# Context keys transposed by DMA in a new order of pieces, and the causal mask added by VectorE inside the row maximum

## The diff under test

1. The three blocks of 512 context keys are no longer transposed by TensorE. GpSimd multiplies their rows by the norm's weight along the row (before, the weight was a scale for each partition behind the transpose), ScalarE copies the normed rows to 16 bits, VectorE makes the low half, and SyncE issues two DMA transposes for each block. The 65 leftover keys and the keys of x stay with TensorE.
2. The causal mask is not a matmul at the end of the last score chunk. VectorE adds it in PSUM in one instruction that also takes the maximum of those 128 columns; the columns behind them have a maximum of their own.
3. Context pieces come ahead of the keys of x and the leftover; both query pieces are made two groups ahead; context keys sit in a ring of 8 row blocks; rotation multiplies both swapped halves in one instruction instead of two.

```diff
-JOBS_AT = [[("out", 0), ("out", 1), ("piece", 1)],
-           [("piece", 2), ("piece", 3), ("piece", 4)],
-           [("piece", 5), ("q", 0), ("piece", 6)],
-           [("piece", 7), ("piece", 8)],
-           [("piece", 9), ("kq", 5), ("kq", 4)],
-           [("kq", 1), ("kq", 2), ("kq", 3), ("q", 1)],
-           [("out", 2), ("out", 3)],
-           [("piece", 0)]]
+JOBS_AT = [[("out", 0), ("out", 1), ("piece", 2), ("q", 0)],
+           [("piece", 3), ("piece", 4)],
+           [("piece", 5), ("k", 1), ("piece", 6)],
+           [("piece", 7), ("k", 2), ("out", 2)],
+           [("piece", 8), ("k", 3), ("piece", 9), ("q", 1)],
+           [("piece", 0), ("kq", 4), ("kq", 5)],
+           [("piece", 1)],
+           [("out", 3)]]
...
-POOL_AT = [["q00", "q01"], [(1,), "q10"], ["q11", (2, 3)], ["k", (4, 5)], [(6, 7), (8, 9)], [], [], [(0,)]]
+POOL_AT = [["q10", "q11"], [(2, 3)], [(4, 5)], [(6, 7)], [(8, 9), "k"], [(0,)], ["q00", "q01"], [(1,)]]
...
+            def turn_keys(s, g):
+                par = g % 2
+                sp.wait_ge(q_lo, halves_done(("k", s), g))
+                for t, rows in ((kT_h, kn_h), (kT_l, kn_l)):
+                    sp.dma_start_transpose(t[:, par, (s - 1) * BANK:s * BANK].rearrange("p (t n) -> p t n", n=P), rows[:, :])\
+                      .then_inc(turned_k, 16)
...
-                    if u in (3, 6) and not last:
-                        turn_queries(u // 3 - 1, g + 1)
+                    if u in (1, 6) and not last:
+                        turn_queries(u // 6, g + 1)
+                    if u in (3, 4, 5) and not last:
+                        turn_keys(u - 2, g + 1)
...
-                else:
-                    pe.wait_ge(pc_norm, pieces_done(PIECES.index(("ctx", 2 * s - 1)), g))
-                    for j in range(4):
-                        last = pe.transpose(PS[:, bank, j * P:(j + 1) * P], kr[:, 4 * (s - 1) + j, :], ident[:, :])
...
-                             (kT_h[:, par, k0:k0 + n], kT_l[:, par, k0:k0 + n]), True, c < CHUNKS - 1)
-                if c == CHUNKS - 1:
-                    last = mm(o[:, 0:P], identb[:, :], mask[:, :], start=False, stop=True)
+                             (kT_h[:, par, k0:k0 + n], kT_l[:, par, k0:k0 + n]), True, True)
...
+            def k_hi_part(s, g, par, bank=None):
+                act.wait_ge(pc_norm, pieces_done(PIECES.index(("ctx", 2 * s - 1)), g))
+                wait(act, turned_k, 32 * (3 * g + s - 1))
+                copy(kn_h[:, :], key_rows(s)).then_inc(q_hi, 1)
...
+            def k_lo_part(s, g, par, bank=None):
+                dve.wait_ge(q_hi, halves_done(("k", s), g))
+                dve.tensor_tensor(kn_l[:, :], key_rows(s), kn_h[:, :], ALU.subtract).then_inc(q_lo, 1)
...
-                dve.reduce_max(mx[:, c:c + 1], PS[:, c, 0:cols(u % LT, c)], AX_X).then_inc(mx_part, 1)
+                w = cols(u % LT, c)
+                if c < CHUNKS - 1:
+                    dve.reduce_max(mx[:, c:c + 1], PS[:, c, 0:w], AX_X).then_inc(mx_part, 1)
+                    return
+                dve.tensor_tensor_reduce(PS[:, c, 0:P], PS[:, c, 0:P], mask[:, :], 1.0, -3e38, ALU.add, ALU.max,
+                                         accum_out=mx[:, c:c + 1]).then_inc(mx_part, 1)
+                dve.reduce_max(mx[:, CHUNKS:CHUNKS + 1], PS[:, c, P:w], AX_X).then_inc(mx_part, 1)
...
+                if PIECES[ps[0]][0] == "ctx":
+                    pool.tensor_tensor(v, v, wrow[:, :].unsqueeze(1).broadcast_to([P, n, DH]), ALU.mult).then_inc(pool_step, 1)
...
-                step(pool.tensor_tensor(rot[:, 0, :, :], v, cs, ALU.mult))
-                pool.tensor_tensor(rot[:, 1, :, 0:64], v[:, :, 64:DH], sn[:, :, 0:64], ALU.mult)\
-                    .then_inc(pool_step, 1)
+                pool.tensor_tensor(rot[:, 0, :, :], v, cs, ALU.mult).then_inc(pool_step, 1)
                 steps[0] += 1
-                step(pool.tensor_tensor(rot[:, 1, :, 64:DH], v[:, :, 0:64], sn[:, :, 64:DH], ALU.mult))
+                step(pool.tensor_tensor(halves(rot[:, 1, :, :]), halves(v)[:, :, ::-1, :], halves(sn), ALU.mult))
```

More of the change, by code:

```diff
@@ L66 @@
 EPS_LN, EPS_RMS, EPS_Q, EPS_Z = 1e-5, 1e-6, 1e-5, 1e-6
-PIECES = ["q0", "q1", "self", "rem"] + [("ctx", i) for i in range((CT - 1) // 2)]
+PIECES = ["q0", "q1"] + [("ctx", i) for i in range((CT - 1) // 2)] + ["self", "rem"]
 NP = len(PIECES)
 STAGES = 4
-KQ_STEPS = 5
-JOBS_AT = [[("out", 0), ("out", 1), ("piece", 1)],
-           [("piece", 2), ("piece", 3), ("piece", 4)],
-           [("piece", 5), ("q", 0), ("piece", 6)],
-           [("piece", 7), ("piece", 8)],
-           [("piece", 9), ("kq", 5), ("kq", 4)],
-           [("kq", 1), ("kq", 2), ("kq", 3), ("q", 1)],
-           [("out", 2), ("out", 3)],
-           [("piece", 0)]]
@@ L82 @@
-JOB_LIST = [j for jobs in JOBS_AT for j in jobs]
-RING = [j for j in JOB_LIST if j[0] != "q"]
-PREP_SCALES = [(0,), (1,), (2,), (3,), (4, 5), (6, 7), (8, 9)]
-PREP_JOBS = [("piece", 0)] + [j for j in JOB_LIST if j[0] != "out"]
+KQ = [4, 5]
+HALVES = [("q", 0), ("k", 1), ("k", 2), ("k", 3), ("q", 1)]
+KR_RING = 8
+KR_SELF = KR_RING
+KR_REM = KR_SELF + LT
+JOBS_AT = [[("out", 0), ("out", 1), ("piece", 2), ("q", 0)],
[6 more added lines that the diff above has]
+           [("out", 3)]]
@@ new lines @@
+JOB_LIST = [j for jobs in JOBS_AT for j in jobs]
+NO_BANK = ("q", "k")
+RING = [j for j in JOB_LIST if j[0] not in NO_BANK]
+SCALES = [(0,), (1,), (2, 3), (4, 5), (6, 7), (8, 9)]
+NEXT = [("piece", 0), ("piece", 1)]
+PREP_JOBS = [("piece", 0), ("piece", 1), ("piece", 2), ("piece", 3), ("piece", 4), ("q", 0), ("piece", 5), ("k", 1),
+             ("piece", 6), ("piece", 7), ("k", 2), ("piece", 8), ("piece", 9), ("k", 3), ("q", 1), ("kq", 4), ("kq", 5)] + NEXT
+PREP_NORM = {("piece", 2): [(0,)], ("piece", 3): ["q00", "q01", (1,)], ("piece", 4): [(2, 3)], ("piece", 6): ["q10", (4, 5)],
+             ("piece", 7): ["q11"], ("piece", 8): [(6, 7)], ("k", 3): [(8, 9), "k"]}
@@ L96 @@
+POOL_AHEAD = 5
+ROPES = ["q00", "q01", "q10", "q11", "k"]
 ROPE_AFTER = {r: PIECES.index(p) + 1 for r, p in (("k", "self"), ("q0", "q0"), ("q1", "q1"))}
@@ L172 @@
 KEY_COLS = SELF * P + LT * P + CREM
+KEY_ROOM = -(-KEY_COLS // 16) * 16
 assert SELF * P == LAST
@@ L277, in build @@
         qn_l = sm("qn_l", [P, BANK], F16)
-        kT_h = sm("kT_h", [P, 2, KEY_COLS], F16)
-        kT_l = sm("kT_l", [P, 2, KEY_COLS], F16)
+        kn_h = sm("kn_h", [P, BANK], F16)
+        kn_l = sm("kn_l", [P, BANK], F16)
+        kT_h = sm("kT_h", [P, 2, KEY_ROOM], F16)
+        kT_l = sm("kT_l", [P, 2, KEY_ROOM], F16)
         qT_h = sm("qT_h", [P, 2, UNITS, P], F16)
@@ L519, in piece_rows, with key_row, scaled_rows, key_rows @@
                 return qr[:, lt * REP:(lt + 1) * REP, :]
-            return kr[:, piece_tile(p):piece_tile(p) + piece_slots(p), :]
+            return kr[:, key_row(p):key_row(p) + piece_slots(p), :]
+        def key_row(p):
+            kind = PIECES[p]
+            return {"self": KR_SELF, "rem": KR_REM}[kind] if isinstance(kind, str) else 2 * kind[1] % KR_RING
+        def scaled_rows(ps):
+            n = sum(piece_slots(q) for q in ps)
+            v = piece_rows(ps[0]) if len(ps) == 1 else kr[:, key_row(ps[0]):key_row(ps[0]) + n, :]
+            at = squares_at(ps[0])
+            return v, ss[:, at:at + n], n
+        def key_rows(s):
+            at = (s - 1) * 4 % KR_RING
+            return kr[:, at:at + 4, :].rearrange("p t d -> p (t d)")
+        def halves_done(job, g):
+            return g * len(HALVES) + HALVES.index(job) + 1
+        def rows_free(p, g):
+            kind = PIECES[p]
+            if kind in ("q0", "q1"):
+                return halves_done(("q", int(kind[1])), g - 1)
+            if isinstance(kind, str):
+                return 0
+            return (halves_done(("k", 3), g - 1), halves_done(("k", 2), g - 1), halves_done(("k", 1), g))[kind[1] // 2]
         def piece_tile(p):
@@ L530, in kq_view @@
                 return kT[:, par, LAST + LT * P:KEY_COLS], PS[:, bank, 0:CREM], True
-            if s == 5:
-                return kT[:, par, LAST:LAST + LT * P], PS[:, bank, 0:LT * P], False
-            return kT[:, par, (s - 1) * BANK:s * BANK], PS[:, bank, :], True
+            return kT[:, par, LAST:LAST + LT * P], PS[:, bank, 0:LT * P], False
         PREP_BANKS = [TB, TB + 1, OB, XB]
-        prep_at = [sum(k != "q" for k, _ in PREP_JOBS[:n]) for n in range(len(PREP_JOBS))]
+        prep_at = [sum(k not in NO_BANK for k, _ in PREP_JOBS[:n]) for n in range(len(PREP_JOBS))]
         def prep_bank(n):
@@ L543, in prep_user, with prep_group @@
         def prep_user(n):
-            if PREP_JOBS[n][0] == "q" or prep_at[n] < len(PREP_BANKS):
+            if PREP_JOBS[n][0] in NO_BANK or prep_at[n] < len(PREP_BANKS):
                 return None
-            return [j for j in PREP_JOBS if j[0] != "q"][prep_at[n] - len(PREP_BANKS)]
+            return [j for j in PREP_JOBS if j[0] not in NO_BANK][prep_at[n] - len(PREP_BANKS)]
```

(96 more changed lines are left out.)

45 lines of the change are left out of this document (20 added, 25 removed).

## What the kernel has to compute

```python
q = rms_norm((x @ wq).reshape(B, L, 16, 128), q_norm_w)
k = rms_norm((x @ wk).reshape(B, L, 4, 128), k_norm_w)
v = (x @ wv).reshape(B, L, 4, 128)
k_ctx = rms_norm((h_ctx_kv @ wk_ctx).reshape(B, T, 4, 128), k_norm_w)
v_ctx = (h_ctx_kv @ wv_ctx).reshape(B, T, 4, 128)
q = q * cos + rotate_half(q) * sin
k = k * cos + rotate_half(k) * sin
k_full = jnp.repeat(jnp.concatenate([k_ctx, k], axis=1), 4, axis=2)
v_full = jnp.repeat(jnp.concatenate([v_ctx, v], axis=1), 4, axis=2)
mask = jnp.concatenate([jnp.zeros((L, T)), causal], axis=1)
scores = jnp.einsum('blhd,bmhd->bhlm', q, k_full) / sqrt(128) + mask
out = jnp.einsum('bhlm,bmhd->blhd', jax.nn.softmax(scores, axis=-1), v_full)
return out.reshape(B, L, 2048) @ wo
```

## Where the time went without the edit

| what | value |
|---|---|
| median of three runs | 1249.26 us |
| the profiled execution, time and span | 1247.73 us, 1245.9 us |
| PE busy | 1151.2 us (92%), 11339 matmuls |
| DVE busy | 1015.7 us (82%) |
| ACT busy | 816.6 us (66%) |
| POOL busy | 839.9 us (67%) |
| DMA packets of the hardware queue | 70.9% of 16 engines' span |

### Profiler output for the unedited kernel

How to read it: one execution, slowest core, us unless ns; L and a number is a source line. 1 busy time by engine, 2 the same in 40 slices (tenths; PEclk the granted TensorE clock), 3 DMA queues, 4 the chain that set the end, 5 groups by cost and what they waited for, 6 DMA issues and landing times.

```text
span 1245.9 us, 30134 instructions
## 1 busy us (share of the span) xinstructions
PE 1151.2 (92%) x11339; PEld 884.8 (71%) x11339; DVE 1015.7 (82%) x1950; ACT 816.6 (66%) x1897; POOL 839.9 (67%) x1004
## 2 busy tenths in 40 slices
PE   4988799999999999999999999999999986668898
PEld 3876477877778787777777777778778665336556
DVE  6676788988898888988888989889888887996752
ACT  4665577777767777777777777777777644347441
POOL 4984587786969596876869696877869532761132
PEclk9989899999999999999999999999999999889899
DMA  9990568877987869698779878677787998241053
GB/s 270 282 208 26 119 149 170 155 157 169 188 171 160 164 140 170 153 198 177 148 164 156 170 142 177 140 162 153 156 171 150 185 186 247 43 73 22 1 85 85
DMA packets 603889, 188.19 MB, mean 151 GB/s; under 512 B 581312, under 2 KB 596816, under 8 KB 603488
## 3 DMA queue, kind: packets, MB, share of 16 engines
q1 hardware_dynamic: 602720, 182.85, 70.9%
q0 software_dynamic: 1024, 3.42, 1.0%
HBM read 32.72 MB, written 8.26 MB: 33 GB/s over the span
## 4 chain that ended last, share of the span: by engine, by line
POOL 38%; PE 32%; DVE 15%; issue 5%; DMA 4%; ACT 3%; SPq 2%; POOLq 0%; DVEq 0%; ACTq 0%
PE PS L1337 6%; PE PS L1339 6%; PE PS L1338 6%; POOL rs L2124 5%; POOL rot L2138 5%; POOL ph L2151 4%; DVE mx L1898 4%; POOL kr L2130 4%; POOL rs L2123 3%; POOL pl L2154 3%; POOL qr L2143 3%; PE PS L1509 3%; POOL rot L2142 3%; PE PS L1505 2%; PE PS L1506 2%
## 5 line engine op out<-in xcount | busy, mean ns | idle before, releaser
L1898 DVE TENSOR_REDUCE mx<-PS 128x1 f32<-128x512 f32 (+2 forms) x512 | 294.2, 619 | 103.8 <-PE PS L1339 103.4
L1505 PE MATMUL PS<-v_h,pT_h 128*128 128x129 f16 (+1 forms) x1856 | 224.8, 221 | 0.9 <-ACT o_s L1587 0.8
L1506 PE MATMUL PS<-v_l,pT_h 128*128 128x128 f16 (+1 forms) x1856 | 224.7, 220 | 0.0
L2151 POOL CAST ph<-pr_end 128x705 f16<-128x705 f32 (+1 forms) x128 | 113.4, 886 | 144.5 <-ACT pr_end L1683 144.5
L1918 DVE TENSOR_TENSOR pl<-pr,ph 128x1024 f16<-128x1024 f32 x128 | 192.1, 1501 | 0.0
L1337 PE MATMUL PS<-kT_h,qT_h 128*128 128x512 f16 (+2 forms) x512 | 181.6, 355 | 7.6 <-ACT pr L1683 6.3
L1505 PEld LDWEIGHTS PS<-v_h,pT_h 128*128 128x128 f16 (+1 forms) x1856 | 182.3, 98 | 4.2 <-DMA pT_h<-ph 0.9
L1506 PEld LDWEIGHTS PS<-v_l,pT_h 128*128 128x128 f16 (+1 forms) x1856 | 182.4, 98 | 2.5
L1339 PE MATMUL PS<-kT_h,qT_l 128*128 128x512 f16 (+2 forms) x512 | 180.8, 353 | 0.0
L1338 PE MATMUL PS<-kT_l,qT_h 128*128 128x512 f16 (+2 forms) x512 | 180.8, 353 | 0.0
L1683 ACT ACTIVATE pr<-PS,nb 128x1024 f32<-128x1024 f32 x128 | 143.8, 1123 | 54.7 <-DVE nb L1906 54.7
(11 more groups left out here) (291 smaller groups left out, 2907.5 us busy)
## 6 DMA issues: line engine op xcount, KB each, us to landing
stage<-in_ctxT SPq DMA_DIRECT2D x8, 800.5 KB, 8.2
weights_kept<-relay SPq DMA_DIRECT2D x30, 128.0 KB, 2.3
ctx_kept<-ctx SPq DMA_DIRECT2D x4, 800.5 KB, 10.7
ctx<-ctx_kept SPq DMA_DIRECT2D x8, 400.2 KB, 4.2
relay<-in_w_lanes SPq DMA_DIRECT2D x14, 204.9 KB, 3.6
stage<-in_wq SPq DMA_DIRECT2D x4, 512.0 KB, 4.8
relay<-in_wo SPq DMA_DIRECT2D x4, 512.0 KB, 4.2
pT_h<-ph SPq DMA_TRANSPOSE x128, 3.8
```

The costliest lines, as they stand in the source:

```text
L1505: mm(PS[:, OB, 0:DH + 1], pT_h[0:rows, slot, t, :], v_h[0:rows, par, v, :], start=t == 0, stop=False)
L1506: mm(PS[:, OB, 0:DH], pT_h[0:rows, slot, t, :], v_l[0:rows, par, v, :], start=False, stop=False)
L1898: dve.reduce_max(mx[:, c:c + 1], PS[:, c, 0:cols(u % LT, c)], AX_X).then_inc(mx_part, 1)
L2151: pool.tensor_copy(ph[:, slot, HALF:LAST + w], pr_end[:, 0:BANK + w]).then_inc(pool_hi, 1)
```

## A guess before measuring

TensorE was taken to bound the attention. Some 27 us saved there, less 6 us given back for late probabilities and the longer path to the row maximum, gave 1228 us, with a range of 1210 to 1246.

## Measured

The kernel now needs 5.6% more time.

The changed kernel has a median of 1320.26 us over four runs (1319.34 to 1321.75), against 1251.23 us for the kernel before on the same chip: a ratio of 1.056 with a 95% interval of 1.052 to 1.060. The profiled execution has a span of 1317.6 us, 71.7 us above the 1245.9 of before.

What follows compares the result with a forecast made beforehand.

Steps and rivals of the forecast that it cites:

- 27 us saved on TensorE: Attention: dropped f32 transposes and mask matmuls save 1.8 us a group over 15 groups, some 27 us or 2.2%.
- 6 us given back: Attention: 6 of the 27 us lost to probabilities landing later and the longer path to the row maximum.
- what TensorE no longer does comes off the time almost whole: Attention: TensorE, busy 403.39 of 406 us, is the bound, so its saved work shortens the time if no other engine becomes late.
- forecast 1.8 us a group: TensorE in each group: three transpose blocks of 0.44 us, 1.3 us, plus eight mask matmuls of 0.06 us, 0.5 us.
- The DMA share: Attention: six more transposes of four tiles a group raise it from 0.80 to about 0.9, the tightest place.
- The price of the mask: Last score chunk: eight matmuls gone save 0.5 us a group on TensorE; VectorE's split maximum adds 1.2 us a group.
- VectorE's instructions: Last maximum split in two: about 150 ns more than the 480 ns of one, leaving VectorE near 60 of some 66 us.
- GpSimd's added multiplication: Context keys: three more multiplications of 512 columns at about 1.07 us, 3.2 us a group, leaving GpSimd near 56 us.
- The stretch from 494 to 900 us: Attention profile stretch counted as six groups, with TensorE busy 403.39 of 406 us and a group some 66 us.
- The way to a slower kernel: Shared queue: key transposes delay probabilities 2 us in three units a group, net 4.2 us, about 1312 us; slower had chance 0.11.

## Looking back

### Why the prediction was wrong

The forecast was 1228 us, in a range of 1210 to 1246, from 27 us saved on TensorE and 6 us given back. The changed kernel took 1320.26 us, 5.6% more than before.

**The main cause.** The attention lost 3.6 us in each group (56.81 to 60.42 us), and the DMA engines are the main cause: their work nearly fills a group. With ScalarE's new waits removed a group still took 59.42 us; with the key transposes then replaced by small copies it took 56.68 us. So 2.7 of the 3.6 us are the load of the key transposes. The busy share of the DMA engines from 500 to 900 us, times the length of a group, gives the DMA time of a group (a measured busy time, which also holds what transfers cost one another):

| kernel | share | group | DMA time |
|---|---|---|---|
| before | 79.3% | 56.81 us | 45.1 us |
| before, with six extra transposes a group | 88.3% | 57.09 us | 50.4 us |
| before, with the probabilities' tiles moved by 32 bytes | 89.1% | 57.48 us | 51.2 us |
| changed | 93.5% | 60.42 us | 56.5 us |
| changed, without ScalarE's new waits | 94.8% | 59.42 us | 56.3 us |
| the same, key transposes replaced by small copies | 91.9% | 56.68 us | 52.1 us |

The key transposes bring 5.3 us. Another 6.1 us come from the tiles of the probabilities, which the change moved, unintended, off a multiple of 256 bytes in SBUF, so that the sixteen large transposes of a group take from 4.0 us to land instead of 3.4. The two sum to 11.4, and the changed kernel has 11.4 more. Either one alone leaves room in a group of 57 us and costs 0.35% or 0.63%; together they need 56.5 us, and what waits for a transpose gets it late. That the key transposes' load counts in the changed order is shown by taking it out: with ScalarE's new waits removed (rows for all context keys, and three pairs of buffers for the 16-bit halves in turn) the kernel took 1293.26 us, and with the key transposes then replaced by plain copies of 128 by 16 elements 1263.69 us. The address shows in the changed kernel too, in the mean time of a packet, the unit in which the profile counts transfers (share times 400 us and 16 engines, divided by the packets): 21.8 ns in the kernel before, 22.2 with the six transposes added, 24.7 with the tiles moved by 32 bytes, and 24.8 in the changed kernel. What it costs in time is measured in the kernel before alone; the changed kernel was not run with the tiles on a multiple of 256, so what that would recover is open.

The Trainium skill bears on the address: "DMA: Bandwidth & Descriptors", section "How a descriptor splits into AXI transactions", states that a transaction must start at a 256-byte boundary, and that a descriptor which starts elsewhere fetches from the boundary below it and pays for the unused bytes. The runs agree in direction: the fastest landing is 3.4 us on the boundary, 4.0 us at 32 and at 64 bytes past it. Source and destination moved together here, so which of them pays is not shown.

**Who was held up.** The prediction looked at each engine's share of busy time, where ScalarE stood at 297 of 406 us, no limit. It did not ask in what order ScalarE waits. In the changed kernel ScalarE stood 29.4 us of 400 for the low half of a key block, before it could overwrite rows of keys in a ring of eight, and 20.6 us for the landing of the last key transpose, as there is one pair of buffers; the exponentials behind came late and TensorE waited 19.9 us for them. With the ring gone alone the kernel took 1314.62 us: the second wait grew to 31.7 us, and TensorE's granted clock fell from 1.00 to 0.98 in that stretch. With both waits gone it took 1293.26 us. So these waits were worth 27 us of the 70, 13 of them in the thirteen groups, and TensorE then waited 18.7 us of 400 for landings and for no exponential.

**Step by step.**

- That what TensorE no longer does comes off the time almost whole is the step that failed. TensorE was at 99% before, but others had little room left, and it fell to 369 of 400 us in the changed kernel. The work it was spared was near the forecast 1.8 us a group: with ScalarE's waits and the key transposes' load both taken away, its busy time in the thirteen groups was 712.96 us instead of 734.01, 1.6 us a group. Yet the group there took 56.68 us against 56.81, so nearly all of it had become waiting.
- The DMA share was to go to about 0.9, and 6 us were to be given back for late landings and the longer path to the row maximum. This is the term that was mis-sized. With six such transposes a group added to the kernel before, the share was 0.89 and the loss 6 us. In the changed kernel the share was 0.94, with a DMA time equal to a whole group of before, and the loss in the groups 47 us. The shift of addresses could be worked out from the tiles' declarations (two tiles gone, one shorter, two added, two wider) and was not.
- The price of the mask was wrong in sign. Eight matmuls of 0.06 us a group were to save 7 us; with the mask alone moved to VectorE the kernel took 1253.23 us against 1248.85, 0.32% slower (0.05 to 0.59), and TensorE waited longer for GpSimd and for landings. VectorE's instructions were sized well (289 and 352 ns for 480, plus an accumulator read of 141 ns that was not foreseen).
- GpSimd's added multiplication took 1270 ns instead of the 1075 estimated. TensorE's waits for GpSimd's work on the keys rose from 2.4 to 4.2 us in 400, a small part.
- The stretch from 494 to 900 us was called six groups, and a group 66 us long. It is seven, of 56.8 us. This hid how little room there was: 1.8 us saved should have read as 3% of a group, and six more transposes as 5 of some 12 us in which the DMA engines were idle.
- The preparation was left out of the sum. The first exponential came at 144.31 us instead of 134.12, 10 us later, after TensorE had waited 13.8 us for VectorE's last norm of keys, which stood behind the new key halves.
- The way to a slower kernel was named as key transposes that hold up the probabilities in the same queue, 2 us of wait in three units of a group, 1312 us in all. The resource was the right one. The path was not: in the changed kernel TensorE waited 6.3 us of 400 for the probabilities' landings and 19.9 us for exponentials; only with ScalarE's waits gone did the landings come first. That 1312 is near 1320 is partly luck, as 25 us of the loss lie outside the thirteen groups. The chance of 0.11 was far too small for a resource that stood at 0.80 and got 12% more work.

What remains is about 14 us between the changed kernel without ScalarE's waits and the key transposes' load (1263.69 us) and the one before. In its profiled execution 7 us lie ahead of the first exponential (141.46 against 134.12 us), 3.5 in group 0 (69.2 against 65.7 us) and 8 between groups 14 and 15 (67.2 against 59.2 us), while the thirteen groups between give back under 2. In that last stretch TensorE waited 3.0 us for the landing of queries, 2.7 for GpSimd's keys and 2.2 for VectorE's addition of the output to x, where the kernel before has 1.3, 0.3 and none. Which part of the change causes this was not tested.

### What to carry to other kernels

Treat DMA time as an engine's busy time: multiply its share by the length of the repeating stage, add what the change moves there, and compare it with the stage; two additions that cost little alone can fill it together. When a diff changes the size of any tile, work out where the later tiles end up, since the price of a transpose can depend on the address, as here (21.8 against 24.7 ns a packet); the sign is the fastest landing and the time of a packet, as the median landing moves with load too. And before moving work from a stream that can wait to one that works in order, list what each instruction there waits for; with a single buffer, everything behind the next write to it waits for the landing.

### What the runs showed of the hardware that was not expected

- A DMA transpose between SBUF tiles of 14 or 15 blocks of 128 by 128 in 16 bits landed from 3.4 or 3.5 us when both tiles started on a multiple of 256 bytes of the partition, and from 3.9 to 4.1 us at 32 or 64 bytes past one. All eleven kernels showed one or the other; from these positions alone, 128 bytes would fit as the step too. Moved by 32 bytes and nothing else, the kernel before went from 21.8 to 24.7 ns a packet and its DMA share from 79.3% to 89.1%. The Trainium skill, "DMA: Bandwidth & Descriptors", section "Constraints" of the DMA transpose, states that the SBUF side has to be 32-byte aligned. All kernels here met that, and their fastest landings still differed by 0.6 us.
- The addition of a mask with a running maximum in one VectorE instruction comes as two records, 289 ns for 128 columns from PSUM and an accumulator read of 141 ns, which overlaps the next instruction: in these lines of the changed kernel it starts at 718.28 us, as the next reduction does.

```profile
718.08 0.29 DVE L1958 CUSTOM_DVE_ANT_0 PS<-PS,mask 128x128 f32<-128x128 f32 x1
718.28 0.14 DVE L1958 DVE_READ_ACCUMULATOR2_ANT mx<- 128x1 f32 x1
718.28 0.22 DVE L1960 TENSOR_REDUCE mx<-PS 128x1 f32<-128x65 f32 x1
```
